# Another order of five interleaved streams' parts in a six-layer graph network

## The edit

The strings of digits are replaced, on all five engines, in the opening, the body and the closing. Each string has the same length, and each stream as many turns in it; the steps of each stream, the operations, the buffers and the rules for waits are as before. Since the banks go by TensorE's order, another earlier user stands before a bank in places. The cut diff shows the opening of three engines, the body of three and the closing of TensorE and SyncE; the strings left out differ in the same way.

```diff
@@ -112,62 +112,62 @@
 OPENING = {
     "tensor":
-        "320140000011132231213242443403011000002200411113001000223112020222111313133010210000222220200000"
-        "1111113000110110110000002",
+        "301420000013112321123223404043400001102002411110001303211202220023211311100101000223222300202000"
+        "1111113000110110110002000",
     "vector":
-        "0w3202414013w2043ww1w14320000ww001w1110002112231124w0103203230ww22120w10330w10w01233w020w12w1124"
-        "w0w001w01033322213w32120ww0020441211033113w00w0010210w102202w21w10000202012101010101011w30001211"
-        "0000112101011011",
+        "0303013104w1w4w423221ww0200w4w010011w01002221321w00w0w2210313134w220w00211031031w220w2033311w1w4"
...
+        "003311442200321w10020w1ww013w102002w2140100121020201301121010110",
     "sync":
-        "w30241wwww0ww123www4ww000111w0222www133302ww1302www01w01",
+        "0w3w142ww0www31w2w4ww000ww0w111w22210w3332ww3102ww01w01w",
 }
 BODY = {
     "tensor":
-        "232031121221010303304343121231321122240441443343142232332121414410404232342432233301002004404203"
-        "343443232020021010343403043344412113110010314404004343131132121404014104400023224221121420010110"
-        "404242243232010120210011134330332",
+        "223013121221100033304343221311321122214044414333424223331121214404044323422432323301200004240403"
+        "334442233020021010443030343344421113110031014400403334413121241100414104040032422221412120001114"
...
+        "121214103",
     "sync":
-        "20103444243121400030423201114103431222021404233313",
+        "20103444241321400030243201114103431222024104233313",
 CLOSING = {
     "tensor":
-        "203231112220010133303414322231123212104444143343142223332121141440404223342342233130000204440204"
-        "433343322200020143104430302334441113113010104440030334413121201140014410440023222241122100011100"
-        "22223032111202000111033333222332211121133333223321121122113333332222233323332222333333333323",
+        "203231121220100331304343212130322122144144143314342233321112244014404333424221322332000004424003"
+        "443342332200200101433240403334441311131000141404003344311132121400140144040023222241122111000100"
+        "22223230101202101101333330223232211121133333223132122121133333322212233333322222333332333333",
...
+        "21131323221133323222333232333330123",
     "sync":
-        "20103444243121400030423201114130432122021023331321323233",
+        "20103444243121400030243201114130431222021023331321323233",
 }
```

More of the change, by code:

```diff
@@ L114 @@
     "tensor":
-        "320140000011132231213242443403011000002200411113001000223112020222111313133010210000222220200000"
-        "1111113000110110110000002",
+        "301420000013112321123223404043400001102002411110001303211202220023211311100101000223222300202000"
+        "1111113000110110110002000",
     "vector":
-        "0w3202414013w2043ww1w14320000ww001w1110002112231124w0103203230ww22120w10330w10w01233w020w12w1124"
-        "w0w001w01033322213w32120ww0020441211033113w00w0010210w102202w21w10000202012101010101011w30001211"
-        "0000112101011011",
+        "0303013104w1w4w423221ww0200w4w010011w01002221321w00w0w2210313134w220w00211031031w220w2033311w1w4"
+        "w2w010013w3w02223012321w0w0003110123w1100020w00201240211212031000ww00121010101010121432w02010110"
+        "0102110w10110101",
     "scalar":
-        "12043ww0w0432423110w00ww011100023200213031114244111w02232w00w22123033000w110230330w1021412w03100"
-        "w01011w22220330122210121031331w31w01240w022w022w21120040110101w00301221000010000011203",
+        "30001w3w32411w4004022w0ww11130032021200301211ww0221201403144w22023301003w01102033w40132111w02003"
+        "10w121220w3203201w23211001311w0210102202232110w2w3020w114010104002211w0001000000113203",
     "pool":
-        "402024313104011320w002ww1w0132100202ww11010012202002101110031110",
+        "003311442200321w10020w1ww013w102002w2140100121020201301121010110",
     "sync":
-        "w30241wwww0ww123www4ww000111w0222www133302ww1302www01w01",
+        "0w3w142ww0www31w2w4ww000ww0w111w22210w3332ww3102ww01w01w",
 }
@@ L130 @@
     "tensor":
-        "232031121221010303304343121231321122240441443343142232332121414410404232342432233301002004404203"
-        "343443232020021010343403043344412113110010314404004343131132121404014104400023224221121420010110"
-        "404242243232010120210011134330332",
+        "223013121221100033304343221311321122214044414333424223331121214404044323422432323301200004240403"
+        "334442233020021010443030343344421113110031014400403334413121241100414104040032422221412120001114"
+        "044022243232110020210011143330332",
     "vector":
[L135 to L138, removed]
+        "232020210443011232444211211330343234142242312233234123240240120414133310034322240032320223144400"
+        "443203303243344034112343001320302442141243030443113433304002110401314410434400240121404134214103"
+        "302303201021402440442410431122101240002410011301324010220342024143111423010012330103012242032321"
+        "013113201122124412133130413",
     "scalar":
-        "034100124134420321003143313113442311121240334404224103414021123024003143211420442422400342223230"
-        "144001033021402013223413011420432203100303301140333434120011214413201312433402412203104331421141"
-        "44122014440402311223200243124230440130233142104420322020023312000101342233431130423",
+        "103412001434421002013334113313121344121243304422101440143140232024001131232044424244232040223230"
+        "144102003302101422033410113242304200313003033403114334211001244112330121334402214230334104211414"
+        "10414421204403211322040224332144210003234314014220230022020120330101432234311334230",
     "pool":
-        "003232201143323232214114343312204434343320220404423310040404431331010034421101010042442121140032"
-        "212121103",
+        "003232211343232322111443433202404343432302204044133010404044313310102042141010104042421231100232"
+        "121214103",
     "sync":
-        "20103444243121400030423201114103431222021404233313",
+        "20103444241321400030243201114103431222024104233313",
 }
@@ L160 @@
-        "3323",
+        "320020220134143122442112331430143434221242003022334231324421243241130013134042023322324243104204"
+        "043302330424343142134103003232034024141204134330441343330001201410123441430424004013404114324131"
+        "032002304104104224044214103121212004020410011231302123002021011334213201003101320212002312310313"
+        "211221231233013131202123212311212312331133222132233323212233233233322322123332333233333223333332"
+        "3333",
     "scalar":
-        "043002411314204030231313413121432341121140434304002244114311222304001312143242042442240032422313"
@@ L163 @@
-        "440001013304022041322331011342224000331334000310132343411100213143421023312202444130330414211414"
-        "041221440144023112232320032213303042011120220320020321320001021233333112332113122331313131233111"
-        "213321322033223222333223322223231333333333323",
+        "030011241344240003323141313132143402101244131344022411340411300242021131443202442423404022232213"
+        "404100103231020422043113032414322030031300432011303343410011214432312103431042221433031041421411"
+        "441022440144023211233220301221330200312201202302012002033101322330331132321311232313131313232133"
@@ L166 @@
+        "211113223322323322432223322232333333333331023",
     "pool":
-        "003230221134233232421114343321204434433032242004423310040404341331010044120110100224213110023212"
-        "21131032322113332322233323233313323",
+        "003232213413232302214114343324021434433322200404433010404043413310120041240113010022121102403212"
+        "21131323221133323222333232333330123",
     "sync":
-        "20103444243121400030423201114130432122021023331321323233",
+        "20103444243121400030243201114130431222021023331321323233",
```

## The program it belongs to

```python
def reference(x, adj, ...):
    h = jnp.maximum(_layernorm(x), 0.0)
    x = x + _L0_gnn_ref(h, adj, ...)   # 12 heads: softmax(q k / sqrt(32) + beta adj, masked where adj is 0) v
    h = jnp.maximum(_layernorm(x), 0.0)
    x = x + _L1_gnn_ref(h, adj, ...)   # 2 layers: h W h^T left and right of the diagonal, exp, times adj,
                                       # normalised, times (h W_lin + b), layer norm, relu
    h = jnp.maximum(_layernorm(x), 0.0)
    x = x + _L2_gnn_ref(h, adj, ...)   # 2 layers: softmax(h h^T) times adj, normalised; upper part with h Wl,
                                       # diagonal with h Ws, lower part with h Wr, layer norm, relu
    h = jnp.maximum(_layernorm(x), 0.0)
    x = x + _L3_gnn_ref(h, adj, ...)   # 12 heads: softmax(q k * scale + adj) v, then Wo and bo
    return x
```

## The kernel as it stood

| | |
|---|---|
| time, median of 3 runs | 2837.66 us (2836.6 to 2837.8) |
| the profiled execution: its span | 2827.8 us |
| TensorE matmul busy | 2684.8 us, 95% |
| TensorE weight load busy | 2018.8 us, 71% |
| VectorE busy | 2458.8 us, 87% |
| ScalarE busy | 1940.5 us, 69% |
| GpSimd busy | 1410.7 us, 50% |
| DMA queue q1 (the transposes and most else) | 157.64 MB, 30.2% of 16 engines' span |
| HBM read and written | 31.72 MB and 12.58 MB |

### Its profile

One profiled execution on the slowest core, in us unless ns is written; L12 is line 12 of the kernel. 1 busy time (PEld: TensorE's weight loads), 2 busy tenths in 40 slices (PEclk: granted clock), 3 DMA queues, 4 the chain that ended last, 5 costly groups with the idle time before them and its releaser, 6 DMA issues. The chain is left out here.

```text
span 2827.8 us, 85379 instructions
## 1 busy us (share of the span) xinstructions
PE 2684.8 (95%) x32384; PEld 2018.8 (71%) x32384; DVE 2458.8 (87%) x6758; ACT 1940.5 (69%) x6754; POOL 1410.7 (50%) x2331
## 2 busy tenths in 40 slices
PE   5789999999999999999999999999999999999996
PEld 4567777777777777777777777777777777777764
DVE  7878888889888888889889889888899889888885
ACT  7557676676677776676676776776776676766653
POOL 1745554554544554554554544554555544544553
PEclk9999999999999999999999999999999999999998
DMA  7322332233232332332233332333233233332320
GB/s 204 103 50 54 58 66 56 57 65 60 52 65 55 58 65 56 56 66 58 55 65 61 55 61 60 59 60 58 57 63 65 49 62 62 57 58 54 56 40 23
DMA packets 546322, 175.69 MB, mean 62 GB/s; under 512 B 513664, under 2 KB 545664, under 8 KB 545664
## 3 DMA queue, kind: packets, MB, share of 16 engines
q1 hardware_dynamic: 536704, 157.64, 30.2%
q10 hardware_dynamic: 9216, 12.59, 1.3%
HBM read 31.72 MB, written 12.58 MB: 16 GB/s over the span
## 5 line engine op out<-in xcount | busy, mean ns | idle before, releaser
L991 PE MATMUL bank<-w_hi,ht 128*128 128x384 f16 x3840 | 1041.9, 327 | 0.3 <-DVE t L920 0.3
L991 PE MATMUL bank<-ht,w_hi 128*128 128x128 f16 x9216 | 823.7, 220 | 41.7 <-DMA ht<-qk 34.0
L991 PEld LDWEIGHTS bank<-ht,w_hi 128*128 128x128 f16 x9216 | 722.7, 98 | 117.0 <-issue 66.9
L991 PE MATMUL bank<-ht,w_lo 128*128 128x128 f16 x4608 | 800.1, 220 | 0.0
L991 PE MATMUL bank<-w_lo,ht 128*128 128x384 f16 x1920 | 627.5, 327 | 0.0
L729 ACT ACTIVATE t<-t,few 128x128 f32<-128x128 f32 x1536 | 595.9, 398 | 7.7 <-POOL qk L602 1.9
L991 PEld LDWEIGHTS bank<-w_hi,ht 128*128 128x128 f16 x3840 | 379.4, 99 | 229.8 <-issue 3.5
L991 PEld LDWEIGHTS bank<-ht,w_lo 128*128 128x128 f16 x4608 | 453.7, 98 | 0.0
L588 POOL TENSOR_TENSOR h<-h,row 128x384 f32<-128x384 f32 x256 | 258.2, 1009 | 173.7 <-DVE h L970 173.6
L593 POOL TENSOR_TENSOR few<-few,powers 128x1 f32<-128x1 f32 x256 | 141.5, 553 | 380.8 <-DVE few L828 380.5
L720 ACT ACTIVATE qk<-bank 128x256 f16<-128x256 f32 x576 | 210.1, 377 | 167.5 <-PE bank L991 167.4
(11 more groups left out here) (123 smaller groups left out, 5398.8 us busy)
## 6 DMA issues: line engine op xcount, KB each, us to landing
x<-in_x_dram SPq DMA_DIRECT2D x64, 192.0 KB, 2.3
out_dram<-h ACTq DMA_DIRECT2D x64, 192.0 KB, 1.9
ht<-qk SPq DMA_TRANSPOSE x384, 2.8
w_hi<-in_weights_dram SPq DMA_DIRECT2D x9, 576.0 KB, 5.0
w_lo<-in_weights_dram SPq DMA_DIRECT2D x8, 576.0 KB, 5.3
adj<-in_adj_dram SPq DMA_DIRECT2D x64, 64.0 KB, 2.2
row<-in_rows_dram SPq DMA_DIRECT2D x1, 1920.0 KB, 9.7
row<-in_rows_dram SPq DMA_DIRECT2D x1, 1536.0 KB, 10.9
```

The costliest lines, as they stand in the source:

```text
L991: m = nc.tensor.matmul(out, a, b, start=(first and n == 0), stop=(last and n == 3 * len(left) - 1))
```

## Measured

Slower: a run takes 3.4% more time than it did.

The kernel with the new order takes 2936.6 us (median of 4 runs, 2931.3 to 2941.8) against 2837.7 us (2836.6 to 2839.7) with the old one: 98.9 us more, a ratio of 1.034 (95% interval 1.032 to 1.036).

What follows compares the result with a forecast made beforehand. TensorE was taken as the bound, busy 2684.8 of 2827.8 us, so only its idle time could move. Middle, opening and closing summed to 2837.7 - 13 - 3 + 4 = about 2826 us, range 2796 to 2868 us.

Steps and rivals of the forecast that it cites:

- the same instructions mean the same busy time: Whole span: every instruction is kept, so TensorE's 2684.8 us busy time should stay; only its 143.0 us idle can move.
- a third of the middle's waits, 13 us, would go: From 400 to 2500 us, TensorE's waits total 40.5 us; a third, about 13 us, was expected to go.
- the opening would win 3 us: First 280 us: first weight asked for behind two graphs instead of five, 3 us less of TensorE's 61.6 us idle.
- the closing lose 4 us: Closing: stream 2's earlier store gains 0 us, as stream 3 sets the end; less alternating of the two costs 4 us.
- The way to the other side: Repeated body: a VectorE turn set too early blocks those behind, 3 us more in each of 11 repeats, giving 2871 us.
- the loss had no cap while the gain had one: Middle: gain capped by all its TensorE idle, 54.9 us; loss uncapped; chances 0.48 faster, 0.17 within 0.2%, 0.35 slower.

## Afterwards

### Why the prediction was wrong

The main cause of the 98.9 us: the new order makes VectorE's operations with two SBUF tensors start while GpSimd is in a 384-column addition, and there they stand still until the addition is nearly over. Of such operations 197 started inside one (with at least 0.1 us of it left) after the change and 36 before, and they took some 0.5 us longer each. VectorE's busy time rose from 2458.8 to 2551.7 us with every instruction the same. With GpSimd's four additions of a row cut to 16 columns in both orders, each behind a one-column power (0.8 us together, instead of about 1.0), the difference between the orders fell from 98.9 to 35.1 us. Up to 16 of these 64 us could come from GpSimd's results being there 0.23 us sooner, an estimate from what 0.59 us more on each addition cost the new order, 40.0 us. So this comparison puts the collision at 48 to 64 us. That it isn't latency alone is shown within the new order: with a second power, GpSimd took 1.40 us for each and so longer than the 1.04 us of the full kernel, and the time was still 36 us lower. The other 35 us belong to the order of the body too, as the new body between the old opening and closing took 2933.7 us, and their cause is open.

The Trainium skill, in "SBUF — State Buffer", section "Who interferes with whom", says that a VectorE instruction with two SBUF inputs contends with a GpSimd instruction that reads SBUF, and that one with at most one SBUF input does so only in a two-port mode. The trace agrees for the wide additions (L950: 1.07 us instead of 0.29; L920 with a bank as input: 550 ns against 548). Of such a pair, the same page of the Trainium skill says in its section "SBUF: two separate sides", the one that starts first gets the shared ports for the whole instruction, and the other fully blocks. For one-column powers on GpSimd the trace shows no such block: in the kernel before, 303 of the two-tensor operations started inside one and took 0.004 us longer on the average, though the power takes 0.55 us. There the measurement decides.

Point by point:

- That the same instructions mean the same busy time, so that only TensorE's idle time can move. This is the step that failed. It was said of TensorE alone, whose busy time rose by 28.0 us, and VectorE's was not asked about at all. VectorE's rose by 92.9 us: how long one of its operations takes depends on what GpSimd does beside it, and an order decides just that. TensorE's idle time then grew by 84.0 us, from 143.0 to 227.0.
- That a third of the middle's waits, 13 us, would go. They went from 40.5 to 102.6 us in the stretch from 400 to 2500 us. (The repeated part took 211.6 us before, not 220, a slip that changes nothing.) The gain was a guess from the look of the strings; no row said which waits would go. The wait for the transposing DMA did shrink, from 25.0 to 18.1 us, and it didn't matter.
- That the opening would win 3 us and the closing lose 4 us. With old ends and the new body the kernel took 2933.7 us, with all strings new 2936.6, medians of overlapping runs. So their sum is small, as forecast. The 3 us of the opening don't show: in the first 280 us TensorE was idle for 66.0 us instead of 61.6, with the new body's start in it. No run has the closing by itself.
- The way to the other side, VectorE blocked in its order, repeated 11 times, at 3 us for each repeat. The engine and the repetition were right. The term was mis-sized: 8.9 us more for each repeat instead of 3 us, of which about 7.5 us is VectorE's own busy time; in 11 repeats that makes 98 us. The range ended at 2868 us, even below the 2871 us that the forecast's own way to the other side gave. And what blocked was mainly not a turn set too early, but the operation itself, held off after its start. Naming VectorE and the repeats was sound reasoning; that the blocking would come from GpSimd was not foreseen.
- That the loss had no cap while the gain had one. The loss did go far beyond the range, and the range should have allowed for it: there were 54.9 us of TensorE's idle time to win in the middle, in a kernel in which VectorE is 89% busy there and everything hangs on a fixed order.

The profile before held a warning. VectorE was busy 88.8% of the middle and idle for only 24 us in each repeat of 211.6 us. And it already showed that the old order mostly kept clear of the four wide additions, which took 581 us in all and were met 13 times: three VectorE forms with two SBUF inputs stood at almost the times that they have beside narrow additions in the old order (L950 296 ns against 292, L970 608 against 607, L909 570 against 558). It didn't keep clear of GpSimd altogether. L837 stood at 612 ns against 568, from meeting the two additions that sum scores (L602 and L605).

### What to carry to other kernels

Where VectorE and GpSimd share the work, an order is also a choice of what runs beside what: compare the mean of each VectorE form whose inputs all lie in SBUF with its fastest executions, and if it is higher, look for GpSimd operations over many columns at the same time. Keep such pairs apart in the order, or give GpSimd's wide operation to another engine, or let one VectorE input come from PSUM; of these only the first is what the runs here compared. And don't judge one engine's string by itself: in the new order with narrow additions, putting back the old string of SyncE alone cost 65 us, and moving a few of TensorE's turns to remove its largest grown wait cost 18.5 us.

### What the runs showed of the hardware

- A 384-column addition on GpSimd holds off VectorE's operations with two SBUF tensors nearly to its end: 0.29 us became 1.07 us for an operation that started 0.08 us into it. GpSimd's own additions got longer too, but less: L588 went from 1009 to 1015 ns, L578 from 1006 to 1050, L637 from 1005 to 1157.
- What holds is not the time that GpSimd is busy. In the new order with 16-column additions and two powers ahead of each, GpSimd was busy 1625 us instead of 1455, and VectorE's busy time still fell by 92 us, as beside one-column powers its operations with two SBUF tensors took only 0.004 us longer (471 of them).
- A 256-column addition of GpSimd holds such operations off as well. In the old order with two powers ahead of each narrow addition, 48 started inside L602's addition and took 0.42 us longer each; L837 went from 568 ns, with one power, to 621 ns.
- GpSimd, busy for half the span, has little slack in either order: some 0.57 us more on each of 576 additions cost 40.0 us in the new order and 46.2 us in the old one, where it also moved the 256-column additions onto VectorE's operations (VectorE 33.3 us busier).
